# Channel attention: query weight and bias moved from the query buffers to the scores

## The diff under test

Row d of a score block, sum over n of (q[n,d] wq[d] + bq[d]) k[n,e], is written as wq[d] times the sum of q[n,d] k[n,e], plus the sum of bq[d] k[n,e]. The first product takes the normalised x as it is. The second has the bias row, the same in all 64 token partitions, as its stationary operand. ACT copies the second product from PSUM to SBUF, and DVE joins both with one scalar_tensor_tensor per set. The maximum and the subtraction then read SBUF instead of PSUM. DVE also takes over one of the eight key buffers (quarter 0, set "l"), POOL adds the output bias to x behind all keys, and the order on PE, ACT and DVE is shifted.

```diff
@@ -122,7 +122,7 @@
     small["L0a_bo"] = row(i[a + "bo"])
     a = "L0_xattn_"
     for s in "gl":
-        small["L0x_wq" + s], small["L0x_bq" + s] = row(i[a + "wq" + s]), row(i[a + "bq" + s])
+        small["L0x_wq" + s], small["L0x_bq" + s] = column(i[a + "wq" + s]), row(i[a + "bq" + s])
         small["L0x_wk" + s], small["L0x_bk" + s] = row(i[a + "wk" + s]), row(i[a + "bk" + s])
         small["L0x_wv" + s], small["L0x_bv" + s] = column(i[a + "wv" + s]), column(i[a + "bv" + s])
     small["L0x_wp"], small["L0x_bp"] = column(i[a + "wp"]), row(i[a + "bp"])
@@ -1309,19 +1309,20 @@
 
 
     nc = c.nc
-    s = signals(c, "q_scaled q_ready k_scaled k_ready v_ready scores_ps max_ready shifted exp_ready sum_ready "
-                "inv_ready gain_ready weights_ready turned y_ps based added")
+    s = signals(c, "k_scaled k_ready k_scaled_first k_first v_ready scores_ps bias_taken combined max_ready shifted "
+                "exp_ready sum_ready inv_ready gain_ready weights_ready turned y_ps based added")
     following = unit_norm(c, 1)
     SETS = "gl"
     of_set = lambda a, i: a[:, i * 512:(i + 1) * 512].rearrange("p (t d) -> p t d", t=HT)
-    q_of = lambda q, i: of_set(c.room(q % 2), i)
     k_of = lambda q, i: of_set(c.room(2 + q % 2), i)
+    bias_part = lambda q: c.room(0)[:, (q % 2) * 512:(q % 2 + 1) * 512].rearrange("p (b n) -> p b n", b=2)
     vT = lambda i: c.room(4 + 2 * i, 2)
 
     score = lambda q: c.room(8)[:, (q % 2) * 512:(q % 2 + 1) * 512]
     turned = lambda q: c.room(9)[:, (q % 2) * 512:(q % 2 + 1) * 512]
     blocks_of = lambda a: a.rearrange("p (b m e) -> p b m e", b=2, e=32)
-    score_ps = lambda q: c.ps[:, 2 * (q % 2):2 * (q % 2) + 2, 0:256].rearrange("p b (m e) -> p b m e", e=32)
+    product_ps = lambda q: c.ps[:, 2 * (q % 2):2 * (q % 2) + 2, 0:256]
+    bias_ps = lambda q: c.ps[:, 2 * (q % 2):2 * (q % 2) + 2, 256:512]
     y_ps = c.ps[:, 4:8, 0:P].rearrange("p h (t d) -> p t h d", t=HT)
     stat = lambda q, i: c.tiny[:, q].rearrange("p a b -> p (a b)")[:, i * 16:(i + 1) * 16]
     blocked = lambda a: a.rearrange("p (b m) -> p b m", b=2)
@@ -1331,17 +1332,28 @@
     @block.tensor
     def _(pe):
         def scores(q):
-            pe.wait_ge(s.q_ready, 2 * (q + 1))
-            pe.wait_ge(s.k_ready, 2 * (q + 1))
+            pe.wait_ge(s.k_ready, 2 * q + 1)
+            if q == 0:
+                pe.wait_ge(s.k_first, 1)
             if q >= 2:
-                pe.wait_ge(s.shifted, q - 1)
+                pe.wait_ge(s.combined, 2 * (q - 1))
+                pe.wait_ge(s.bias_taken, q - 1)
+            keys = c.room(2 + q % 2).rearrange("p (i t d) -> p t i d", i=2, t=HT)
             for t in range(HT):
-                for i in range(2):
+                for b in range(2):
+                    for h in range(4):
+                        ch = slice(32 * h, 32 * h + 32)
+                        products = c.ps[ch, 2 * (q % 2) + b, 0:256].rearrange("p (i t e) -> p t i e", i=2, t=HT)
+                        pe.matmul(products[:, t], c.h[part(b), HT * q + t, ch], keys[part(b), t, :, ch],
+                                  start=True, stop=True, tile_position=(64 * b, 32 * h))
+            for t in range(HT):
+                for i, n in enumerate(SETS):
                     for b in range(2):
                         for h in range(4):
                             ch = slice(32 * h, 32 * h + 32)
-                            last = pe.matmul(c.ps[ch, 2 * (q % 2) + b, (2 * t + i) * 32:(2 * t + i + 1) * 32],
-                                             q_of(q, i)[part(b), t, ch], k_of(q, i)[part(b), t, ch],
+                            at = 256 + (HT * i + t) * 32
+                            last = pe.matmul(c.ps[ch, 2 * (q % 2) + b, at:at + 32],
+                                             c.w("L0x_bq" + n)[part(b), ch], k_of(q, i)[part(b), t, ch],
                                              start=True, stop=True, tile_position=(64 * b, 32 * h))
             last.then_inc(s.scores_ps, 1)
 
@@ -1355,7 +1367,7 @@
                     for i in range(2):
                         for h in range(4):
                             ch = slice(32 * h, 32 * h + 32)
-                            at = (8 * b + 2 * t + i) * 32
+                            at = (8 * b + HT * i + t) * 32
                             last = pe.matmul(c.ps[part(b), 4 + h, t * 32:(t + 1) * 32],
                                              vT(i)[ch, seq(HT * q + t, b)], turned(q)[ch, at:at + 32],
                                              start=(i == 0), stop=(i == 1), tile_position=(32 * h, 64 * b))
@@ -1364,9 +1376,9 @@
         scores(0)
         scores(1)
         for q in range(QUARTERS):
-            values(q)
             if q + 2 < QUARTERS:
                 scores(q + 2)
+            values(q)
 
     @block.scalar
     def _(act):
@@ -1375,25 +1387,38 @@
                 act.activation(vT(i)[:, quarter(q)], c.ctxT[:, quarter(q)], ACT.Identity,
                                bias=c.w("L0x_bv" + n), scale=c.w("L0x_wv" + n)).then_inc(s.v_ready, 1)
 
+        def take_bias(q):
+            act.wait_ge(s.scores_ps, q + 1)
+            if q >= 2:
+                act.wait_ge(s.combined, 2 * (q - 1))
+            act.copy(bias_part(q), bias_ps(q)).then_inc(s.bias_taken, 1)
+
         take_values(0)
+        take_bias(0)
         take_values(1)
+        take_bias(1)
         for q in range(QUARTERS):
             act.wait_ge(s.shifted, q + 1)
             act.activation(score(q), score(q), ACT.Exp, scale=D ** -0.5).then_inc(s.exp_ready, 1)
             if q + 2 < QUARTERS:
+                take_bias(q + 2)
                 take_values(q + 2)
 
     @block.gpsimd
     def _(g):
         for q in range(QUARTERS):
             for i, n in enumerate(SETS):
+                if q == 0 and i == 1:
+                    continue
                 if q >= 2:
                     g.wait_ge(s.scores_ps, q - 1)
+                done = 2 * q + i - (q > 0)
                 g.tensor_tensor(k_of(q, i), c.ctx_tok[:, own(q)], bcast(c.w("L0x_wk" + n), 1, HT), ALU.mult)\
                     .then_inc(s.k_scaled, 1)
-                g.wait_ge(s.k_scaled, 2 * q + i + 1)
+                g.wait_ge(s.k_scaled, done + 1)
                 g.tensor_tensor(k_of(q, i), k_of(q, i), bcast(c.w("L0x_bk" + n), 1, HT), ALU.add)\
                     .then_inc(s.k_ready, 1)
+        for q in range(QUARTERS):
             g.tensor_tensor(c.x[:, own(q)], c.x[:, own(q)], bcast(c.w("L0x_bp"), 1, HT), ALU.add)\
                 .then_inc(s.based, 1)
         for q in range(QUARTERS):
@@ -1401,25 +1426,28 @@
 
     @block.vector
     def _(v):
-        def queries(q):
-            if q >= 2:
-                v.wait_ge(s.scores_ps, q - 1)
-            for i, n in enumerate(SETS):
-                v.tensor_tensor(q_of(q, i), c.h[:, own(q)], bcast(c.w("L0x_wq" + n), 1, HT), ALU.mult)\
-                    .then_inc(s.q_scaled, 1)
-            for i, n in enumerate(SETS):
-                v.wait_ge(s.q_scaled, 2 * q + i + 1)
-                v.tensor_tensor(q_of(q, i), q_of(q, i), bcast(c.w("L0x_bq" + n), 1, HT), ALU.add)\
-                    .then_inc(s.q_ready, 1)
+        def first_keys():
+            v.tensor_tensor(k_of(0, 1), c.ctx_tok[:, own(0)], bcast(c.w("L0x_wkl"), 1, HT), ALU.mult)\
+                .then_inc(s.k_scaled_first, 1)
+            v.wait_ge(s.k_scaled_first, 1)
+            v.tensor_tensor(k_of(0, 1), k_of(0, 1), bcast(c.w("L0x_bkl"), 1, HT), ALU.add).then_inc(s.k_first, 1)
 
         def less_max(q):
             v.wait_ge(s.scores_ps, q + 1)
-            v.tensor_reduce(blocked(stat(q, 0)), score_ps(q), AX.X, ALU.max).then_inc(s.max_ready, 1)
-            v.wait_ge(s.max_ready, q + 1)
+            v.wait_ge(s.bias_taken, q + 1)
             if q >= 2:
                 v.wait_ge(s.turned, q - 1)
-            v.tensor_tensor(blocks_of(score(q)), score_ps(q), bcast(blocked(stat(q, 0)), 3, 32), ALU.subtract)\
-                .then_inc(s.shifted, 1)
+            for i, n in enumerate(SETS):
+                of_set = slice(i * P, (i + 1) * P)
+                v.scalar_tensor_tensor(out=score(q).rearrange("p (b n) -> p b n", b=2)[:, :, of_set],
+                                       in0=product_ps(q)[:, :, of_set], scalar=c.w("L0x_wq" + n),
+                                       in1=bias_part(q)[:, :, of_set], op0=ALU.mult, op1=ALU.add)\
+                    .then_inc(s.combined, 1)
+            v.wait_ge(s.combined, 2 * (q + 1))
+            v.tensor_reduce(blocked(stat(q, 0)), blocks_of(score(q)), AX.X, ALU.max).then_inc(s.max_ready, 1)
+            v.wait_ge(s.max_ready, q + 1)
+            v.tensor_tensor(blocks_of(score(q)), blocks_of(score(q)), bcast(blocked(stat(q, 0)), 3, 32),
+                            ALU.subtract).then_inc(s.shifted, 1)
 
         def weights(q):
             v.wait_ge(s.exp_ready, q + 1)
@@ -1445,13 +1473,11 @@
             v.wait_ge(s.added, q + 1)
             measure(v, following, c.x, q, HT)
 
-        queries(0)
```

(9 more changed lines are left out.)

## The program it belongs to

```python
def _channel_attention(qm, km, vm, scale):                 # (32, 64, 128) each, 4 heads of 32 channels
    ...
    scores = jnp.einsum('bhdn,bhen->bhde', qh, kh) * scale  # a sum over the 64 tokens n of a sequence
    attn = jax.nn.softmax(scores, axis=-1)
    out = jnp.einsum('bhde,bhen->bhdn', attn, vh)
    ...
# q is the normalised x; k and v are both ctx_1024; every w and b is a vector of 128 channels
att_global = _channel_attention(q * wqg + bqg, k * wkg + bkg, v * wvg + bvg, scale)
att_local = _channel_attention(q * wql + bql, k * wkl + bkl, v * wvl + bvl, scale)
att = att_global + att_local
return 2.0 * att * wp + bp
```

## The kernel as it stood

| | us |
|---|---|
| median of 3 runs (lowest, highest) | 1642.39 (1635.13, 1648.23) |
| span of the profiled execution | 1644.7 |
| the stretch 130.40 to 184.70, which holds the stage | 54.30 |
| DVE busy in it | 51.15 |
| POOL busy in it | 35.09 |
| PE busy in it | 15.96 |
| ACT busy in it | 8.29 |

### Its profile

One profiled execution on the slowest core, in us unless ns is written; L12 is line 12 of the kernel. 1 busy time (PEld: TensorE's weight loads), 2 busy tenths in 40 slices (PEclk: granted clock), 3 DMA queues, 4 the chain that ended last, 5 costly groups with the idle time before them and its releaser, 6 DMA issues. The chain is left out here.

```text
span 1644.7 us, 35633 instructions
## 1 busy us (share of the span) xinstructions
PE 1194.3 (73%) x14064; PEld 906.3 (55%) x14064; DVE 1058.7 (64%) x2853; ACT 624.9 (38%) x1479; POOL 619.4 (38%) x694
## 2 busy tenths in 40 slices
PE   6982518858999869656688854189947886776978
PEld 5652417746888736545355643078834551463556
DVE  4988611247999847834678598233469956866972
ACT  2641103314777746312455331012214423643533
POOL 3437353432333335444133125723343334424420
PEclk9995559978999879767677765589969857867979
DMA  8900035651000069022000100245510000000000
GB/s 268 155 3 2 13 103 162 184 166 26 3 3 3 3 89 123 2 73 80 0 2 1 27 1 5 83 140 183 165 61 1 1 1 1 2 2 1 2 1 27
DMA packets 72010, 89.13 MB, mean 54 GB/s; under 512 B 5823, under 2 KB 59138, under 8 KB 71200
## 3 DMA queue, kind: packets, MB, share of 16 engines
q1 hardware_dynamic: 65824, 76.89, 19.9%
q0 software_dynamic: 6016, 9.93, 1.7%
HBM read 56.55 MB, written 32.69 MB: 54 GB/s over the span
## 5 line engine op out<-in xcount | busy, mean ns | idle before, releaser
L769 POOL TENSOR_TENSOR arena<-arena,small 128x1024 f32<-128x1024 f32 x80 | 156.4, 1959 | 117.7 <-ACT arena L651 76.0
L380 POOL TENSOR_SCALAR var_eps<-moments 128x1 f32<-128x1 f32 (+1 forms) x136 | 35.8, 263 | 359.2 <-DVE moments L373 359.2
L700 ACT ACTIVATE arena<-arena 128x1024 f32<-128x1024 f32 x80 | 84.7, 1059 | 144.2 <-DVE arena L844 144.1
L566 PE MATMUL ps<-arena,q 64*64 64x512 f32 x640 | 102.3, 712 | 28.7 <-POOL arena L769 13.3
L576 PEld LDWEIGHTS ps<-small,arena 128*128 128x128 f32 x640 | 81.5, 157 | 66.9 <-issue 34.9
L576 PE MATMUL ps<-small,arena 128*128 128x128 f32 x640 | 99.7, 305 | 12.2 <-ACT arena L700 9.9
L725 ACT COPY arena<-ps 128x512 f32<-128x512 f32 x160 | 87.0, 589 | 53.7 <-PE ps L576 53.0
L1608 PEld LDWEIGHTS ps<-expert_ring,arena 128*128 128x128 f32 (+1 forms) x864 | 104.5, 192 | 2.9
L1608 PE MATMUL ps<-expert_ring,arena 128*128 128x128 f32 (+1 forms) x864 | 104.7, 275 | 0.0
L588 PEld LDWEIGHTS ps<-vx,arena 128*64 128x64 f32 x2560 | 89.9, 150 | 15.4 <-issue 11.6
L588 PE MATMUL ps<-vx,arena 128*64 128x18 f32 x2560 | 98.0, 221 | 0.3 <-DVE x L858 0.3
(11 more groups left out here) (363 smaller groups left out, 2912.9 us busy)
## 6 DMA issues: line engine op xcount, KB each, us to landing
expert_ring<-L2f_in SPq DMA_DIRECT2D x23, 704.0 KB, 4.2
expert_ring<-L0f_in SPq DMA_DIRECT2D x23, 578.0 KB
slots_L0f<-blank SPq DMA_DIRECT2D x1, 8385.0 KB, 56.3
slots_L2f<-blank SPq DMA_DIRECT2D x1, 8385.0 KB, 58.3
small<-small_in SPq DMA_DIRECT2D x1, 4231.5 KB, 19.1
expert_ring<-L1f_in SPq DMA_DIRECT2D x8, 512.0 KB
arena<-slots_L0f SPq DMA_DIRECT2D x23, 129.0 KB
arena<-slots_L2f SPq DMA_DIRECT2D x23, 129.0 KB
```

The lines of the kernel that those rows point to most:

```text
L566: last = pe.matmul(c.ps[part(b), m], c.q[part(m), at:at + S], kx(t)[part(m), b * 512:(b + 1) * 512], start=True, stop=True)
L700: act.activation(buf(k), buf(k), ACT.Exp, scale=exp_scale).then_inc(s.probs_ready, 1)
L769: g.tensor_tensor(kx(t).rearrange("p (b h k) -> p b h k", b=2, k=S), bcast(of_tile, 2, HEADS // 2), bcast(bcast(c.w("head_of_row"), 2, S), ...
```

## Forecast, written ahead of the run

DVE was taken to bound the stage; following the waits, the last norm comes 8 to 9 us earlier, so 1642.4 - 8.6 gives some 1634 us. The prediction was 1633 us, between 1621 and 1643.

## On the chip

Run time went down by 0.61%.

The kernel after took 1629.11 us (median of 6 runs, 1624.76 to 1632.60) beside 1638.69 us for the kernel before, timed beside it: a ratio of 0.9939, 95% interval 0.9910 to 0.9968, so 9.6 us or 0.6% faster.

The account below looks back on a forecast made before the run.

Parts of the forecast that it names:

- VectorE is the bound: Stage from 130.5 to 184.6 us: DVE bounds it, busy 19.79 of 20 us between 140 and 160 us.
- VectorE loses about 18 us of work: DVE in the stage: 24.6 us of query operations removed, about 3 us for first keys and 3.2 for joins added.
- Not all of it comes back, because the keys pace the first half: First half of stage: POOL makes a quarter's keys every 6 us; seven buffers last until about 152 us.
- The scores cost 2.3 us instead of 1.54: Scores grow from 64 products of 32 columns to 96, a third of 64 columns, about 2.3 us instead of 1.54.
- The last scores at 155 us, the last norm at 176: End of stage, following waits: last scores about 155 us, weights 168, addition 173, norm 176; 8 to 9 us earlier.
- The clock does not fall further here: Clock in the stage: already at 0.50, so more products can hardly lower it further.
- Everything behind starts earlier: After the stage: what follows should start earlier, giving 1642.4 - 8.6, some 1634 us.
- The other side: Each quarter's steps run serially, some 13 us times four behind 5 us of keys; stage ends 3 us later, about 1645 us.

## Afterwards

### Why the prediction was right

The main cause: VectorE bounded this stage, and the change took away 16 of its operations, 24.6 us, for cheaper ones. Its busy time in the stage fell from 51.15 to 36.83 us and the stage from 54.08 to 46.25. That it is this work, and not the new order of the instructions, was shown from both sides: with the order alone changed the stage took 52.40 us and the kernel 0.9990 of the time before; with the 16 operations put back into the changed kernel the stage took 56.61 us and the kernel 1.0030 of the time before. The new arithmetic in the old order was not run, so how much of the gain needs the order too stays open.

The forecast of 1633 us (its own sum gave 1634) was 0.9943 of the 1642.39 known then; the measured ratio is 0.9939. The mechanism was right, but that it came so close is in part luck. Two errors offset each other: the forecast took 18.4 us of work away (24.6 less 3 and 3.2) and gave 9.8 of it to waits, where 14.3 and 6.5 were measured. And the stage gave 0.8 us less than the 8.6 forecast, the kernel 1.0 more, with an interval of almost 10 us around it.

- *VectorE is the bound.* Right. Busy time alone did not decide it, since between 140 and 160 us VectorE was busy for 19.79 us and GpSimd for 19.53. The runs did: with VectorE's 51 us of work kept and the order changed, the stage stayed at 52.40 us, and with that work put back into the new kernel it was 10.4 us longer, though GpSimd had the same operations to do.
- *VectorE loses about 18 us of work.* Too much: it lost 14.3. The first keys took 2.33 us (0.69 and 1.64) where 3 were forecast, and the eight operations that join the two products of scores 3.5 where 3.2 were. What the sum lacked is that the subtraction of the maximum now has two operands in SBUF instead of one in PSUM: its four instances went from 2.8 to 5.3 us, 0.69 us for the one without GpSimd's work beside it and 1.27 to 1.77 for the three with it. With the joined scores kept in PSUM they took 2.8 us again. A scaling of 16 columns also went from 0.9 to 1.8 us over its four instances, by one that took 1.11 us. That leaves 15.4 us; of the last 1.1, a division of 512 columns took 0.2 more, and the rest is that neighbouring operations overlap in the records, by 1.9 us before and 1.1 after. The Trainium skill says in "SBUF — State Buffer", section "Who interferes with whom", that a VectorE instruction with two SBUF inputs contends with a GpSimd instruction that reads SBUF, and one with at most one, outside the two-port modes, does not; the trace agrees for these subtractions, and for the joins (one tensor in PSUM, one in SBUF), which took 0.48 us on average beside GpSimd.
- *Not all of it comes back, because the keys pace the first half.* Right that some is lost, too high in size (9.8 us forecast), half right in its reason. Of the 14.3 us, 6.5 turned into idle time: VectorE idled 2.9 us before (54.08 less 51.15) and 9.4 after (46.25 less 36.83). But 6.21 us of that is one wait, for the first scores, and the keys were ready 1.1 us after it began; the rest were the products and the copy of ScalarE. For the second quarter's scores it waited 0.85 us, though GpSimd made keys for 19.5 us. From then on VectorE's own work and the scores were nearly even: with the subtractions 2.5 us cheaper the stage was only 0.76 us shorter.
- *The scores cost 2.3 us instead of 1.54.* The products of the first quarter took 4.30 us (135.34 to 139.64), with a gap of 1.51 us in them that the forecast did not have; without it 2.79. With the second product issued as 16 instead of 64 products, the gap went, the products took 2.04 us, the first join started 6.31 us into the stage instead of 8.57, and the stage was 1.53 us shorter.
- *The last scores at 155 us, the last norm at 176.* From the start of the stage that is 24.5 and 45.5 us; measured were 27.7 and 46.25. The last scores were late because the first values stood in front of them on TensorE, and both had a gap (1.22 and 1.40 us); the last keys had been ready 20.0 us into the stage. VectorE was still busy with the quarter before, so most of this did not reach the end.
- *The clock does not fall further here.* Right: it was granted at 0.50, 1.2 GHz, in the stage before and after, with PE busy for 20.80 us instead of 15.96.
- *Everything behind starts earlier.* The medians moved by 9.6 us, the stage by 7.8, and the interval (5.2 to 14.7 us, from the ratio) holds both. That the stages behind gained anything of their own is not shown: the stretch right behind took 55.1 us with the change and 55.2 with the order alone changed, and the run with the queries put back was 2.5 us longer in the stage than before and 4.1 us in the median.
- *The other side: keys, scores, copy and the rest run one after another, 13 us for each quarter, and the kernel takes 1645 us.* This did not come. The joins of the four quarters began 4.0, 7.2 and 8.65 us apart (140.38, 144.42, 151.60 and 160.25 us), so the quarters overlapped.

### What to carry to other kernels

A scale and a bias on one side of a product of activations can often be moved behind the product, where the data are smaller: here 8192 columns of VectorE work (16 operations of 512) became 2048 (8 of 256), paid with products and copies on engines that had room. Forecast what comes back by going through the waits, not by the work removed: of 14.3 us removed, 7.8 came back. Issue small products as few wide ones: 16 in place of 64 for each quarter took 2.26 us off the first scores and 1.53 off the stage, though not measurably off the kernel. Where an operand moves from PSUM to SBUF, look at what GpSimd does at that moment.

### What was not expected of the hardware

TensorE's stream of instructions has gaps of its own. In the stage after, a gap of 1.51 us stands behind 188 matmul records (counted from the stage's first), and five more, of 0.48, 1.53, 1.22, 1.40 and 1.37 us, behind 316, 571, 699, 826 and 954 records, with "issue" as the only reason. The steps are 128 records or twice that, give or take one. What TensorE waits for stands in the DMA records of the profile, which have a queue named "instruction" (packets, MB, share of the DMA engines' time over the whole kernel):

```profile
q8 instruction: 114, 1.87, 0.5%
```

These are blocks of 16 KB, one for every 251 of TensorE's 28,640 matmul and weight-load records. At the end of each of the six gaps, such a block had begun to move 2.3 to 2.5 us earlier and had landed 1.4 to 1.5 us earlier; for the first gap, which ended at 139.32 us, it began at 136.90 and landed at 137.88. In the sixteen gaps of this stage in the other profiles the two times were 2.2 to 2.9 and 1.2 to 1.5 us. So the gaps are, as far as these records show, waits for the next block of instructions.

A wait for another engine just before takes the place of a gap. In the kernel with the wider second product no gap was seen until behind some 442 records, which is two times 128 further on than the first one above; at the two places passed without a gap, TensorE had waited 3.10 and 1.24 us for other engines shortly before. The kernel before has three gaps; in front of the first, its third quarter of scores had followed the values without a wait:

```profile
156.00 0.84 PE L1343 MATMUL ps<-arena 64*32 64x32 f32 x58
...
158.13 0.95 PE L1343 MATMUL ps<-arena 64*32 64x32 f32 x70 [1.29 <-issue]
```

With the order alone changed from that kernel, TensorE had the same 1024 records to run, waited 3.06 us or more for other engines in front of every 128 of them, and had no gap. Where no other engine held it, in the stage after, three gaps ended 3.55 and 3.60 us apart (155.04, 158.59 and 162.19 us), with 127 or 128 records between two of them, although 128 records of scores run in 1.54 us and 128 of values in 2.25 without a gap.

The Trainium skill says in "Runtime: NRT & Kernel Launch", section "Instruction fetch mechanics", that instructions are fetched in blocks of 256 and that crossing a block is mostly hidden. A matmul record has a weight load beside it, so the spacing seen here agrees with such blocks by count; that it is hidden does not hold for these small products, where 1.2 to 1.5 us showed five times in 46 us.
